# Row-sum reciprocals of an attention kernel: spread over partitions by DMAs through DRAM in place of TensorE transposes

## The chip, the cores and the metric

One Trainium2 chip, one core. The time is the device time of one execution in microseconds (us). The kernel before was run three times: median 697.52 us, from 696.82 to 697.78.

## The reference

The input x has shape 2 x 1024 x 128. It is normalised to xn; a causal attention of 16 heads of 64 and a mixture of 64 experts (top 3 of them for each token) both read xn, and the result is x + attention * silu(experts). The part around the change is the attention:

```python
q = jnp.einsum('ahe,bce->bach', W_Q, x)
k = jnp.einsum('ahe,bce->bach', W_K, x)
v = jnp.einsum('ahe,bce->bach', W_V, x)
scores = jnp.einsum('bach,baCh->bacC', k, q)
masked = jnp.where(causal, scores, jnp.float32(-MASK_VAL))
attn = jax.nn.softmax(masked / np.float32(np.sqrt(D_HEAD)), axis=-1)
z = jnp.einsum('bacC,baCh->bach', attn, v)
out = jnp.einsum('aeh,bach->bce', W_O, z)
```

The softmax's division is done late: the exponentials are multiplied with v first, and z is then scaled by the reciprocal of each row's sum.

## The kernel before, in words

The 16 heads go in 8 pairs. Each engine runs a body for each pair: first (pair 0), second (1), mid (2 to 6, one loop), last (7), and end, which holds what pair 7 leaves over. A body has 32 steps. Step s takes item s, a tile of 128 rows: batch b = s // 16, row tile i = (s % 16) // 2, head h = s % 2. TensorE makes the item's scores (L597 to L600), VectorE their minimum (L1026), ScalarE the exponentials and the row sums (L766). TensorE transposes the exponentials of the item of two steps before (L612), and ScalarE (L785) and VectorE (L1041) copy them to probsT. The scores of an item wait for the exponentials of two items before.

Between these stand the "uses" of two PSUM banks, ps_m, which alternate. Tables written out by hand (FIRST, MIDDLE, FINAL, L91 to L117) say in which step which use comes; all engines follow them in order. MIDDLE serves second and mid, and end in part. The uses are the projections q, k, v of the next scores, the expert layer in four pieces (tok, up, hidT, down), and for each (b, g), where g is a group of four row tiles, three uses: rsum, pv and out.

- The reciprocals of eight row sums per partition are made by VectorE (L1047) in steps 8, 16 and 24 for (0, 0), (0, 1) and (1, 0), and in step 0 of the next body for (1, 1). ScalarE widens each to 64 columns (rec_wide, L792).
- rsum (L635 to L643): four transposes on TensorE turn rec_wide so that the reciprocal of a row lies along the columns in all 64 partitions of its head; ScalarE copies the bank to rec_rows (L821).
- pv (L644 to L663): v times probsT, on TensorE, 16 or 32 matmuls; VectorE multiplies the bank by rec_rows into z_sb (L1070).
- out (L664 to L671): z times W_O, on TensorE; VectorE adds it to s_acc (L1079).

hidT (L683) transposes the hidden layer of an expert pair after ScalarE's Gelu. A mid body computes five Gelus in one go in step 2 (L844 to L851), with a table load before and after.

SyncE issues the plain DMAs from one queue, in an order of its own (L395 to L479): load_heads (weights of the next pair), load_up 2 (tokens and first weights of an expert pair), load_wo after out(1, 1), then, after both halves of k of b = 1, stack(1), twelve copies of 128 KB that put the halves of q and k for the scores of b = 1 in place (L353 to L360). After up(0) and up(1) come load_up 3 and 4, then results_out for five expert pairs (L430: one store and four loads each, 25 issues), then, after k of b = 0, stack(0) for the next body, and load_up 0 and 1 after up(3) and up(4).

GpSimd scatters the tokens to the experts in 48 indirect DMAs (L521) once the routing is known, and gathers the results in 48 more (L530) once every expert result is stored; the last of these is down(6) of step 11 of the last body (L447 to L449). VectorE then sums, and multiplies into the output.

Of the kernel before, what the change touches and what calls it, by code (L numbers as in the profile page):

```python
# [49 lines left out]
P = 128  # L50
# [28 lines left out]
def chunk_plan():  # L79
# [31 lines left out]
    1: [("tok", 5), ("q", 1, 0), ("rsum", 1, 1)], 3: [("tok", 6), ("pv", 1, 1), ("hidT", 0)], 4: [("up", 5)],  # L111
# [3 lines left out]
    14: [("rsum", 0, 0)], 15: [("pv", 0, 0)], 19: [("rsum", 0, 1)], 21: [("v", 1, 1)], 23: [("pv", 0, 1)],  # L115
    25: [("out", 0, 0)], 27: [("rsum", 1, 0)], 30: [("pv", 1, 0)], 31: [("out", 1, 0), ("out", 0, 1)],
# [3 lines left out]
def misc_plan(kind):  # L120

    def has(use):
        left = use[0] in ("rsum", "pv", "out") and use[1:] == (1, 1)
        return {"second": use[0] not in ("hidT", "down"), "end": left}.get(kind, True)

    table = {"first": FIRST, "last": FINAL}.get(kind, MIDDLE)
    steps = {s: [use for use in uses if has(use)] for s, uses in table.items()}
    number = {use: n for n, use in enumerate(use for s in sorted(steps) for use in steps[s])}
    return steps, number
# [18 lines left out]
          ("end", 4): [("sum", 3), ("finish", 3)]}  # L148
# [11 lines left out]
def build(nc, x, wq, wk, wv, wo, gate_w, gate_b, w1, b1, w2, b2, out):  # L160
    slots = nc.dram_tensor("slots_dram", [E * CAP, D], F32).ap()
    results = nc.dram_tensor("results_dram", [E * CAP, D], F32).ap()
# [4 lines left out]
    with ExitStack() as ctx:  # L167
# [40 lines left out]
        rec_wide = sb("rec_wide", [P, 2, 2 * GRP, DH])  # L208
# [82 lines left out]
        rec_ready = sem("rec_ready")  # L291
# [49 lines left out]
        def _(sp):  # L341
# [19 lines left out]

            def load_up(pair, e):
# [32 lines left out]
            def body(p, kind):  # L395
# [8 lines left out]

                if kind == "end":
                    return
# [49 lines left out]
                if kind == "last":  # L456

                    sp.wait_ge(stacked[1], 192 * (p + 1))
                    sp.dma_start(x_late, x_v).then_inc(x_again, 16)
                    return  # L460
                if own:
                    for e in (3, 4):
                        sp.wait_ge(*up_done[e - 3])
                        load_up(first_pair + e, e)
                for e in range(MID_FFN):
                    results_out(e)

                for i in range(2):
                    sp.wait_ge(*k_done[0, i])
                sp.wait_ge(scores_ready, scored_half)  # L470
# [65 lines left out]
        def _(pe):  # L536
# [45 lines left out]
            def body(p, kind):  # L582
# [33 lines left out]
                def misc_use(use):  # L616
# [18 lines left out]
                    if what == "rsum":  # L635
                        _, b, g = use

                        pe.wait_ge(rec_ready, 4 * p if b and g else 4 * p + 2 * b + g + 1)
                        for i in range(GRP):
                            last = pe.transpose(  # L640
                                o[:, P * i:P * i + P],
                                rec_wide[:, g, 2 * i:2 * i + 2, :].rearrange("p h d -> p (h d)"), ident[:, :])
                        return last  # L643
# [67 lines left out]
        def _(act):  # L711
# [42 lines left out]
            def body(p, kind):  # L754
# [34 lines left out]
                def widen(p, b, g):  # L789

                    act.wait_ge(rec_made, 4 * p + 2 * b + g + 1)
                    act.activation(rec_wide[:, g, :, :], row_rec[:, g, :, :].to_broadcast([P, 2 * GRP, DH]),  # L792
                                   ACT.Copy).then_inc(rec_ready, 1)

                def consume(use):
# [14 lines left out]
                    elif what == "rsum":  # L810
                        _, b, g = use

                        if (b, g) == (1, 0):
                            wait_misc_done(act, p, kind, ("pv", 0, 0))
                        elif (b, g) == (0, 1) and kind != "first":
                            wait_misc_done(act, p, kind, ("pv", 1, 1))
                        elif kind != "first":
                            for i in range(2):
                                act.wait_ge(misc_done[i], uses_before(p, kind, i))
                        wait_misc_ready(act, p, kind, use)  # L820
                        act.activation(rec_rows[:, g, :], ps_m[bank][:, :], ACT.Copy).then_inc(misc_done[bank], 1)  # L821
# [8 lines left out]
                for s in range(ITEMS):  # L830
# [6 lines left out]
                    if s == 0 and kind != "first":  # L837
                        widen(p - 1, 1, 1)
# [3 lines left out]
                    if s and s % 8 == 0 and kind != "end":  # L842
# [301 lines left out]
```

## Time and profile before

| | |
|---|---|
| median of three runs | 697.52 us |
| span of the profiled execution, first to last instruction | 696.7 us |
| TensorE busy, 4888 matmuls | 630.2 us, 90% |
| VectorE busy | 443.5 us, 64% |
| ScalarE busy | 435.8 us, 63% |
| GpSimd busy | 100.1 us, 14% |
| granted TensorE clock, mean | 0.965 |
| DMA packets, bytes | 66,068, 85.82 MB |
| DMA packets under 512 bytes | 10,280 |

Busy time is what the profiler recorded for the instructions of an engine. Matmuls overlap in the pipeline, so the time that one takes away from the others is the distance between two starts and not its duration. The clock is given as a share of full speed, 2.4 GHz; the other level is 1.2 GHz.

### The profile page before, as it was taken

To read this page: it belongs to the slowest core of one execution; us is meant where nothing else is said; L and a number is where in the kernel's file an instruction comes from. 1 tells how busy PE (TensorE), PEld (TensorE's weight loads), DVE (VectorE), ACT (ScalarE), POOL (GpSimd) and SP (SyncE) were. 2 spreads that over 40 slices of the span, in tenths; PEclk is the share of its full clock that TensorE was granted. 3 is DMA by queue.
4 is the path that set the end of the run, shared out by engine and by line. 5 is a ranking of instruction groups with operands and counts; after the bars stand their busy time and mean duration, and the time that the engine had idled before them with its cause. 6 is when DMAs were issued, how large, how long until landed. Compare 5 with 4: busy or idle time off the path is not lost.

```text
span 696.7 us, 15188 instructions
## 1 busy us (share of the span) xinstructions
PE 630.2 (90%) x4888; PEld 407.9 (59%) x4888; DVE 443.5 (64%) x834; ACT 435.8 (63%) x1032; POOL 100.1 (14%) x113
## 2 busy tenths in 40 slices
PE   3688998299999999999999999999999999998980
PEld 1555565155667756666667756666667756575540
DVE  7589574165756758475756758475756758466783
ACT  3365664256587656866587656866587756877540
POOL 2001777200000000000000000000000000017773
PEclk9699999589999999999999999999999999999995
DMA  3604140545650577145750477145750477126223
GB/s 98 205 1 99 38 119 16 149 102 172 169 177 18 129 217 212 60 115 149 191 174 18 125 231 197 57 121 145 191 172 21 124 230 189 45 82 180 52 54 83
DMA packets 66068, 85.82 MB, mean 123 GB/s; under 512 B 10280, under 2 KB 31164, under 8 KB 66032
## 3 DMA queue, kind: packets, MB, share of 16 engines
q1 hardware_dynamic: 62960, 80.84, 42.3%
q0 software_dynamic: 3072, 4.52, 2.6%
q8 instruction: 20, 0.33, 0.2%
q14 instruction: 16, 0.13, 0.1%
HBM read 53.54 MB, written 8.39 MB: 89 GB/s over the span
## 4 chain that ended last, share of the span: by engine, by line
PE 69%; POOL 12%; DVE 8%; issue 6%; DMA 2%; ACT 2%; POOLq 1%; SPq 0%; DVEq 0%; ACTq 0%
PE ps_t L612 14%; PE ps_m L661 14%; PE ps_s L597 8%; PE ps_s L598 7%; POOL slots_dram L521 6%; PE ps_m L680 5%; PE ps_m L693 5%; PE ps_m L554 4%; POOL w_sb L530 4%; PE ps_m L669 3%; PE ps_m L686 3%; PE ps_m L558 2%; POOL b_sb L530 2%; DVE row_min L1026 2%; PE ps_s L600 2%
## 5 line engine op out<-in xcount | busy, mean ns | idle before, releaser
L766 ACT ACTIVATE probs<-ps_s,row_min 128x128 f32<-128x128 f32 (+7 forms) x256 | 190.0, 742 | 221.0 <-DVE row_min L1026 218.7
L1026 DVE TENSOR_REDUCE row_min<-ps_s 128x1 f32<-128x128 f32 (+7 forms) x256 | 190.9, 754 | 58.8 <-PE ps_s L600 55.4
L612 PE MATMUL ps_t<-ident,probs 128*128 128x128 f32 x1152 | 177.9, 279 | 8.6 <-DVE probsT L1041 5.7
L612 PEld LDWEIGHTS ps_t<-ident,probs 128*128 128x128 f32 x1152 | 124.5, 142 | 32.0 <-issue 8.8
L597 PE MATMUL ps_s<-q_hl,k_hh 128*128 128x512 f16 (+3 forms) x384 | 127.7, 333 | 13.0 <-ACT probs L766 8.7
L661 PE MATMUL ps_m<-probsT,v_sb 128*64 128x512 f32 (+3 forms) x768 | 130.9, 490 | 0.3 <-ACT probsT L785 0.3
L598 PE MATMUL ps_s<-q_hl,k_ll 128*128 128x512 f16 (+3 forms) x384 | 121.8, 330 | 0.0
L785 ACT ACTIVATE probsT<-ps_t 128x128 f32<-128x128 f32 (+3 forms) x256 | 110.8, 433 | 2.6 <-PE ps_t L612 1.8
L530 POOL DMA_INDIRECT w_sb<-results_dram,from_slot x36 | 36.2, 1004 | 507.6 <-DMA results_dram<-y_sb 496.9
L661 PEld LDWEIGHTS ps_m<-probsT,v_sb 128*64 128x64 f32 x768 | 52.8, 137 | 77.6 <-issue 68.1
L1041 DVE COPY probsT<-ps_t 128x512 f32<-128x512 f32 x128 | 87.4, 683 | 6.2 <-PE ps_t L612 6.0
L901 DVE SCALAR_TENSOR_TENSOR parts<-ps_m,parts 128x512 f16<-128x512 f32 x64 | 42.1, 687 | 58.1 <-ACT parts L733 58.1
L597 PEld LDWEIGHTS ps_s<-q_hl,k_hh 128*128 128x128 f16 x384 | 38.3, 100 | 64.0 <-issue 24.0
L1070 DVE TENSOR_TENSOR z_sb<-ps_m,rec_rows 128x512 f32<-128x512 f32 x32 | 22.0, 689 | 64.4 <-PE ps_m L661 64.3
L600 PE MATMUL ps_s<-mask,ident_b 128*128 128x128 bf16 x256 | 56.8, 222 | 0.0
L521 POOL DMA_INDIRECT slots_dram<-xn,to_slot x48 | 46.8, 976 | 62.0 <-issue 62.0
L554 PE MATMUL ps_m<-xT_hl,w_hl 128*128 128x512 f16 x192 | 50.9, 395 | 2.1 <-DVE parts L901 1.3
L766 ACT ACTIVATION_READ_ACCUMULATOR probs<-ps_s,row_min 128x1 f32 x256 | 50.8, 198 | 0.0
L598 PEld LDWEIGHTS ps_s<-q_hl,k_ll 128*128 128x128 f16 x384 | 38.1, 99 | 20.8 <-issue 1.1
L733 ACT ACTIVATE parts<-ps_m 128x512 f16<-128x512 f32 x64 | 36.2, 604 | 4.8 <-PE ps_m L554 4.6
L669 PE MATMUL ps_m<-w_o,z_sb 128*128 128x128 f32 x256 | 34.4, 279 | 2.3 <-issue 2.3
L669 PEld LDWEIGHTS ps_m<-w_o,z_sb 128*128 128x128 f32 x256 | 30.9, 192 | 7.4 <-DVE tokT L1083 4.9
(94 smaller groups left out, 585.2 us busy)
## 6 DMA issues: line engine op xcount, KB each, us to landing
w_sb<-w_in SPq DMA_DIRECT2D x32, 512.0 KB, 3.7
w_sb<-w_in SPq DMA_DIRECT2D x64, 256.0 KB, 2.9
q_hl<-parts SPq DMA_DIRECT2D x64, 128.0 KB
k_hh<-parts SPq DMA_DIRECT2D x64, 128.0 KB
k_ll<-parts SPq DMA_DIRECT2D x64, 128.0 KB
b_sb<-b_in SPq DMA_DIRECT2D x64, 128.0 KB, 3.7
slots_dram<-w_sb SPq DMA_DIRECT2D x4, 512.0 KB, 4.1
tok<-slots_dram SPq DMA_DIRECT2D x32, 64.0 KB, 2.0
```

What stands on the lines that cost most here:

```text
L521: pool.indirect_dma_start(slots, bass.IndirectOffsetOnAxis(ap=to_slot[:, n:n + 1], axis=0), xn[:, t, :], None, bounds_check=E * CAP - 1, o ...
L530: pool.indirect_dma_start(gathered[t // GRP][:, t % GRP, k, :], None, results, bass.IndirectOffsetOnAxis(ap=from_slot[:, n:n + 1], axis=0) ...
L554: last = pe.matmul(ps_m[bank][:, :], w, x[:, at:at + W4], start=(m == 0), stop=(m == 2))
L597: pe.matmul(o, k_hh[b][:, h, rows], q_hl[b][:, h, cols], start=True, stop=False)
L598: last = pe.matmul(o, k_ll[b][:, h, rows], q_hl[b][:, h, cols], start=False, stop=not has_diagonal)
L612: last = pe.transpose(ps_t[n % 2][:, P * (j % GRP):P * (j % GRP) + P], probs[:, t % SLOTS, P * j:P * j + P], ident[:, :])
L661: last = pe.matmul(o[DH * h:DH * h + DH, off:W4], v_sb[b][:, j, DH * h:DH * h + DH], probsT[g][:, h, j, off:W4], start=(j == 0), stop=(j = ...
L669: last = pe.matmul(o[:, P * i:P * i + P], z_sb[:, g, P * i:P * i + P], w_o[:, :], start=True, stop=True)
L766: act.activation(probs[:, t % SLOTS, 0:n], ps_s[t % 2][:, 0:n], ACT.Exp, bias=row_min[:, t % 4:t % 4 + 1], scale=-1.0, accum_out=row_sum[: ...
L785: act.activation(probsT[g][:, h, GRP * g:i + 1, P * (i % GRP):P * (i % GRP) + P], ps_t[n % 2][:, 0:P * m].rearrange("p (a b) -> p a b", b= ...
L1026: dve.tensor_reduce(row_min[:, t % 4:t % 4 + 1], ps_s[t % 2][:, 0:P * (i + 1)], AX_X, ALU.min).then_inc(min_ready, 1)
L1041: dve.tensor_copy(probsT[1][:, h, 0:GRP, P * (i % GRP):P * (i % GRP) + P], ps_t[n % 2][:, :].rearrange("p (a b) -> p a b", b=P)).then_inc( ...
```

## The change

The steps rsum go, and with them the widening on ScalarE, the four transposes on TensorE and ScalarE's copy to rec_rows. In their place SyncE issues a function spread for each (b, g): it waits for the reciprocals, writes those of each head to a DRAM tensor of 512 floats (two DMAs, 512 elements of 4 bytes each, turned on the way), waits for both, and reads each row back broadcast over 64 partitions into rec_rows (two DMAs). VectorE's product into z_sb waits for these DMAs instead of rsum's copy; the next reciprocals of the same buffer wait for an earlier spread's writes. pv(1, 1) moves from step 2 to step 4 of MIDDLE, behind hidT(0), out(1, 1) from step 4 to 6, and the last sum of the end from step 4 to 6. In SyncE's order, spread of the former pair's (1, 1) stands first in a body, (0, 0) behind load_wo, (0, 1) between load_up 3 and load_up 4, and (1, 0) between results_out and stack(0). In the last body (0, 0) stands ahead of the stores of results 2 to 6.

```diff
 MIDDLE = {
-    1: [("rsum", 1, 1)], 2: [("pv", 1, 1)], 4: [("out", 1, 1), ("hidT", 0)], 5: [("q", 1, 0), ("q", 1, 1)],
-    7: [("down", 0), ("hidT", 1)], 8: [("tok", 0)], 9: [("tok", 1), ("down", 1), ("hidT", 2)],
+    4: [("hidT", 0), ("pv", 1, 1)], 5: [("q", 1, 0), ("q", 1, 1)],
+    6: [("out", 1, 1)], 7: [("down", 0), ("hidT", 1)], 8: [("tok", 0)], 9: [("tok", 1), ("down", 1), ("hidT", 2)],
...
-    13: [("hidT", 4), ("v", 1, 0)], 14: [("rsum", 0, 0), ("up", 0)], 15: [("pv", 0, 0)],
-    16: [("out", 0, 0), ("v", 1, 1)], 17: [("rsum", 0, 1)], 19: [("tok", 2), ("up", 1)], 20: [("down", 4)],
+    13: [("hidT", 4), ("v", 1, 0)], 14: [("up", 0)], 15: [("pv", 0, 0)],
+    16: [("out", 0, 0), ("v", 1, 1)], 19: [("tok", 2), ("up", 1)], 20: [("down", 4)],
...
-    26: [("rsum", 1, 0), ("k", 0, 1)], 27: [("pv", 1, 0)], 28: [("up", 3)], 29: [("tok", 4), ("v", 0, 0)],
+    26: [("k", 0, 1)], 27: [("pv", 1, 0)], 28: [("up", 3)], 29: [("tok", 4), ("v", 0, 0)],
...
-          ("end", 4): [("sum", 3), ("finish", 3)]}
+          ("end", 6): [("sum", 3), ("finish", 3)]}
...
+    recs = nc.dram_tensor("recs_dram", [B, 2, 2, W4], F32).ap()
...
+            def spread(n, b, g):
+
+                n = n if isinstance(n, int) else sp.snap(sp.to_reg(n))
+                wait = n + 1
+                sp.wait_ge(rec_made, wait)
+                for h in range(2):
+                    sp.dma_start(recs[b, g, h, :].rearrange("(i c) -> c i", c=P),
+                                 row_rec[:, g, :, 0].rearrange("p (i h) -> p h i", h=2)[:, h, :],
+                                 allow_slow_non_contiguous=True).then_inc(rec_out, 16)
+                sp.wait_ge(rec_out, 32 * wait)
+                for h in range(2):
+                    sp.dma_start(rec_rows[DH * h:DH * h + DH, g, :],
+                                 recs[b, g, h:h + 1, :].to_broadcast([DH, W4])).then_inc(rec_in, 16)
...
+                if kind != "first":
+                    spread(4 * p - 1, 1, 1)
...
                     load_wo(p)
+                spread(4 * p, 0, 0)
...
+                if own:
+                    sp.wait_ge(*up_done[0])
+                    load_up(first_pair + 3, 3)
+                spread(4 * p + 1, 0, 1)
...
                 if own:
-                    for e in (3, 4):
-                        sp.wait_ge(*up_done[e - 3])
-                        load_up(first_pair + e, e)
+                    sp.wait_ge(*up_done[1])
+                    load_up(first_pair + 4, 4)
                 for e in range(MID_FFN):
                     results_out(e)
 
+                sp.wait_ge(*done(("pv", 0, 0)))
+                spread(4 * p + 2, 1, 0)
                 for i in range(2):
                     sp.wait_ge(*k_done[0, i])
+                sp.wait_ge(*done(("pv", 0, 1)))
...
-                def widen(p, b, g):
-
-                    act.wait_ge(rec_made, 4 * p + 2 * b + g + 1)
-                    act.activation(rec_wide[:, g, :, :], row_rec[:, g, :, :].to_broadcast([P, 2 * GRP, DH]),
-                                   ACT.Copy).then_inc(rec_ready, 1)
...
+                    if kind != "first" or b:
+                        dve.wait_ge(rec_out, 32 * (4 * p + 2 * b + g - 1))
...
-                        wait_misc_done(dve, p, kind, ("rsum", b, g))
+                        dve.wait_ge(rec_in, 32 * (4 * p if b and g else 4 * p + 2 * b + g + 1))
```

## Rows read from the trace of the kernel before

**Rows 1.** Busy by engine (PE, PEld, DVE, ACT, POOL), clock, DMA share, GB/s.
```profile
300.00:400.00 100.00, 100.00 (x815) 66.42 (x814) 65.60 (x111) 68.41 (x166) 0.00 (x0) 1.00 0.50 134
```

**Rows 2.** Chain of waits in order of time: start, us, what.
```profile
356.37 5.74 PE ps_m L661 x32
...
434.65 5.74 PE ps_m L661 x32
...
622.05 1.53 DMA results_dram<-y_sb
...
686.11 2.52 DMA w_sb<-results_dram,from_slot
```

**Rows 3.** Busy time by engine in two stretches of 4 us, second body.
```profile
120.00:124.00 4.00, 1.22 (x9) 0.74 (x9) 2.27 (x5) 2.92 (x8) 2.92 (x3) 0.85 0.05 10
...
140.00:144.00 4.00, 4.00 (x20) 3.01 (x19) 2.83 (x4) 1.39 (x4) 0.00 (x0) 0.59 0.02 7
```

**Rows 4.** Groups of instructions by line: the transposes and the widening.
```profile
L792 ACT ACTIVATE rec_wide<-row_rec 128x512 f32<-128x512 f32 x32 | 20.2, 632 | 0.0
L640 PE MATMUL ps_m<-ident,rec_wide 128*128 128x128 f32 x128 | 19.5, 275 | 0.0
```

**Rows 5.** Timeline of TensorE in one middle body: start, us, what.
```profile
364.45 0.33 PE L597 MATMUL ps_s<-q_hl,k_hh 128*128 128x384 f16 x1
...
365.05 1.46 PE L554 MATMUL ps_m<-xT_hl,w_hl 128*128 128x512 f16 x6
...
386.25 0.60 PE L640 MATMUL ps_m<-ident,rec_wide 128*128 128x128 f32 x4
386.78 1.08 PE L680 MATMUL ps_m<-w_sb,tokT 128*64 128x512 f32 x4
...
395.56 0.60 PE L640 MATMUL ps_m<-ident,rec_wide 128*128 128x128 f32 x4
395.99 0.27 PE L597 MATMUL ps_s<-q_hl,k_hh 128*128 128x256 f16 x1
...
423.48 0.82 PE L612 MATMUL ps_t<-ident,probs 128*128 128x128 f32 x6
```

**Rows 6.** Timeline of ScalarE, step 2 of that body.
```profile
356.75 0.47 ACT L766 ACTIVATE probs<-ps_s,row_min 128x256 f32<-128x256 f32 x1
...
357.50 1.28 ACT L851 ACT_TABLE_LOAD   x1
358.80 2.71 ACT L851 ACTIVATE hid<-hid 128x512 f32<-128x512 f32 x5
```

**Rows 7.** DMA queue (packets, MB, share of 16 engines); landings of results_dram.
```profile
q1 hardware_dynamic: 62960, 80.84, 42.3%
...
DMA to landing us min/median/max: 1.5/2.6/4.0
```

**Rows 8.** Timeline of SyncE's queue in that body.
```profile
398.98 0.34 SPq L364 DMA_DIRECT2D tok<-slots_dram  x1
...
416.32 0.47 SPq L376 DMA_DIRECT2D b_sb<-b_in  x1
418.89 2.42 SPq L359 DMA_DIRECT2D q_hl<-parts  x4
...
423.91 2.54 SPq L359 DMA_DIRECT2D k_ll<-parts  x4
```

**Rows 9.** Timeline of VectorE in that body.
```profile
393.41 0.19 DVE L1047 RECIPROCAL row_rec<-row_sum 128x8 f32<-128x8 f32 x1
...
411.31 0.19 DVE L1047 RECIPROCAL row_rec<-row_sum 128x8 f32<-128x8 f32 x1
...
420.19 0.68 DVE L1070 TENSOR_TENSOR z_sb<-ps_m,rec_rows 128x512 f32<-128x512 f32 x1
...
422.09 0.68 DVE L1041 COPY probsT<-ps_t 128x512 f32<-128x512 f32 x1
```

**Rows 10.** Busy time and DMA share, as rows 1, in 416 to 418.
```profile
416.00:418.00 2.00, 2.00 (x15) 1.29 (x15) 0.52 (x1) 2.00 (x5) 0.00 (x0) 1.00 0.79 236
```

More of the change, by code:

```diff
@@ L110 @@
 FINAL = {
-    1: [("tok", 5), ("q", 1, 0), ("rsum", 1, 1)], 3: [("tok", 6), ("pv", 1, 1), ("hidT", 0)], 4: [("up", 5)],
+    1: [("tok", 5), ("q", 1, 0)], 3: [("tok", 6), ("pv", 1, 1), ("hidT", 0)], 4: [("up", 5)],
     5: [("hidT", 1)], 6: [("down", 0), ("q", 1, 1), ("k", 1, 0)], 7: [("down", 1), ("hidT", 2), ("hidT", 3)],
@@ L114 @@
     10: [("down", 4), ("hidT", 5), ("hidT", 6)], 11: [("down", 5), ("down", 6), ("k", 1, 1)], 12: [("v", 1, 0)],
-    14: [("rsum", 0, 0)], 15: [("pv", 0, 0)], 19: [("rsum", 0, 1)], 21: [("v", 1, 1)], 23: [("pv", 0, 1)],
-    25: [("out", 0, 0)], 27: [("rsum", 1, 0)], 30: [("pv", 1, 0)], 31: [("out", 1, 0), ("out", 0, 1)],
+    15: [("pv", 0, 0)], 21: [("v", 1, 1)], 23: [("pv", 0, 1)],
+    25: [("out", 0, 0)], 30: [("pv", 1, 0)], 31: [("out", 1, 0), ("out", 0, 1)],
 }
@@ L122, in has @@
     def has(use):
-        left = use[0] in ("rsum", "pv", "out") and use[1:] == (1, 1)
+        left = use[0] in ("pv", "out") and use[1:] == (1, 1)
         return {"second": use[0] not in ("hidT", "down"), "end": left}.get(kind, True)
@@ L207, in build @@
         row_rec = sb("row_rec", [P, 2, 2 * GRP, 1])
-        rec_wide = sb("rec_wide", [P, 2, 2 * GRP, DH])
         probsT = [sb(f"probsT{g}", [P, 2, GRP * (g + 1), W4]) for g in range(2)]
@@ L290, in build @@
         rec_made = sem("rec_made")
-        rec_ready = sem("rec_ready")
+        rec_out = sem("rec_out")
+        rec_in = sem("rec_in")
         t_ready = sem("t_ready")
@@ L459, in body @@
                     sp.dma_start(x_late, x_v).then_inc(x_again, 16)
+                if own:
+                    sp.wait_ge(*up_done[0])
+                    load_up(first_pair + 3, 3)
+                spread(4 * p + 1, 0, 1)
+                if kind == "last":
+                    sp.wait_ge(*done(("pv", 0, 0)))
+                    spread(4 * p + 2, 1, 0)
+                    sp.wait_ge(*done(("pv", 0, 1)))
                     return
                 if own:
-                    for e in (3, 4):
-                        sp.wait_ge(*up_done[e - 3])
-                        load_up(first_pair + e, e)
+                    sp.wait_ge(*up_done[1])
+                    load_up(first_pair + 4, 4)
                 for e in range(MID_FFN):
                     results_out(e)
+                sp.wait_ge(*done(("pv", 0, 0)))
+                spread(4 * p + 2, 1, 0)
                 for i in range(2):
                     sp.wait_ge(*k_done[0, i])
+                sp.wait_ge(*done(("pv", 0, 1)))
                 sp.wait_ge(scores_ready, scored_half)
@@ L634, in misc_use @@
                         return last
[L635 to L643, printed above, removed]
                     if what == "pv":
@@ L809, in consume @@
                         values(b, i, bank)
[L810 to L821, printed above, removed]
                     elif what == "hidT":
@@ L836, in body @@
                         chunk(p, s - 2)
-                    if s == 0 and kind != "first":
-                        widen(p - 1, 1, 1)
                     if s == GATE_STEP and kind == "first":
@@ L841, in body @@
                         act.activation(gate[:, :, :], gate[:, :, :], ACT.Exp).then_inc(gate_exp, 1)
-                    if s and s % 8 == 0 and kind != "end":
-                        widen(p, (s - 8) // 16, (s - 8) // 8 % 2)
                     for e in GELUS.get(kind, {}).get(s, ()):
```

6 rows, old and new, of the table FIRST are left out of this document.

## The prediction

> **What bounds the kernel now.** I read the views in this order: busy time by stretch, the chain of waits in order of time, then the timelines of one middle body on TensorE, ScalarE, SyncE and VectorE. Between 300 and 400 us TensorE is busy without a gap at the full clock of 2.4 GHz, while VectorE and ScalarE are busy two thirds [rows 1]: there a us taken from TensorE is a us gained, and a us in which it waits is a us lost. The chain shows the period: the pv product of (1, 1) starts at 356.37 and again at 434.65, so a middle body takes 78.3 us, and five follow each other [rows 2]. The same chain shows where this ends. The last result of the expert layer is stored from 622.05; from there 48 gathers by GpSimd run one behind the other until 686.11 [rows 2], and they wait for no attention work. So what counts is the time until that store: the second body, five middle ones and eleven steps of the last. The first body ends in idle time, as the scatter comes late: TensorE is busy 1.22 of the 4 us from 120 [rows 3], so nothing saved before that counts.
>
> **What it removes.** 32 times four transposes on TensorE, a widening and a copy on ScalarE. By duration the 128 transposes are 19.5 us [rows 4], but they overlap in the pipeline; their cost is the distance from the first of four to what comes next: 386.25 to 386.78 and 395.56 to 395.99, so 0.53 and 0.43 [rows 5]. Four of them at 0.48 give 1.9 us in a middle body, 9.5 us in five. The 32 widenings (0.63 us each [rows 4]) and the copies cost ScalarE time that it has to spare; I count them at nothing, except that the widening of step 0 stands ahead of the Gelus, which come 0.5 us earlier without it.
>
> **A moved step: hidT(0) ahead of pv(1, 1).** Now pv(1, 1) runs in step 2 for 5.74 us [rows 2], and while it does, ScalarE loads the Gelu table and computes five Gelus: exponential of step 2 at 356.75, table at 357.50, Gelus from 358.80, 2.71 us for five or 0.54 each [rows 6]. With the change hidT(0) comes first in step 4 and needs the first Gelu, and pv is queued behind it. TensorE arrives there at 356.37 - 0.50 (transposes gone) + 0.6 for step 4 (364.45 to 365.05 [rows 5]) + 0.4 for the smaller step 3 = 356.9. The first Gelu ends at 358.80 + 0.54 - 0.5 = 358.84. TensorE waits 2.0 us per middle body, which is the whole gain. The cover was the pv product itself.
>
> **The added transfers.** Each spread is four transfers on SyncE's queue: two that write 512 elements of 4 bytes each to DRAM, a wait for them, two that read them back over 64 partitions. No row shows a transfer of 4-byte pieces. Bounds for the first pair: from below a transfer's quickest landing here, 1.5 us, plus 0.6 for the second issue, 2.1 us; from above, the queue's mean packet: 42.3% of 16 engines for 696.7 us over 62,960 packets is 75 ns, at 64 packets per engine 4.8 us more, 6.9 in all [rows 7]. I take 30 ns a packet, under half the mean, as a 4-byte packet carries next to nothing of the mean's 1,284 bytes: 2.1 + 1.9 = 4.0 us. For the second pair 0.6 + 1.5 to 0.6 + 4.0 us; I take 0.6 + 2.0 = 2.6, between the quickest and the median landing of 2.6 [rows 7].
>
> The Trainium skill (DMA: Bandwidth & Descriptors, Rules for kernel authors) speaks against such a transfer: a non-contiguous last dimension becomes one descriptor per element. The same page (Anatomy of one DMA) fits, for transfers issued by GpSimd, a fixed 2.0 us each plus bytes over bandwidth; worked out as an estimate, the two stages would take 2.6 and about 2.9 us, 1.1 us less together than my sum, and the forecast would be some 5.5 us lower. The landings of 1.5 to 4.0 us [rows 7] surround that fixed figure; no row yet shows the price per element.
>
> **Where a spread is late.** SyncE is one queue. After load_up 4 (398.98) it issues the stores and loads of results_out, 25 issues, until 416.32 + 0.47 = 416.8 [rows 8]. Only then comes spread (1, 0), though its reciprocal was made at 411.31 [rows 9]. With the change load_up 4 also stands behind spread (0, 1): reciprocal made by 393.6 [rows 9], 0.3 for registers and semaphores, 4.0, 1.1 for two more issues = 399.0, against 398.98 - 0.43: 0.4 us late. So rec_rows of (1, 0) lands at 416.8 + 0.4 + 0.3 + 0.5 (loads still in flight: the engines are 0.79 busy from 416 to 418 [rows 10]) + 4.0 + 2.6 = 424.6. The product z for which VectorE will wait started at 420.19 [rows 9]. Behind it in VectorE's queue stand the minimum of step 28 and the copy that ends at 422.77 [rows 9]; TensorE's transposes of step 29 need that copy and start at 423.48 [rows 5]. The margin is 0.7, less 0.4 since TensorE comes earlier: z may start at 420.5. TensorE waits 4.1 us. Bounds: landing at 416.8 + 0.3 + 2.1 + 2.1 = 421.3, wait 0.8; or, with the upper prices, load_up 4 late by 3.3 and 1.2 us of backlog, 433.1 and 12.6.
>
> **Hidden.** Spread (0, 0) is issued after step 8 and used in step 15, (0, 1) after step 16 for step 23: 6 to 8 steps of 2.4 us cover 7 us. Spread (1, 1): its reciprocal comes in step 0, about 2 us into a body; ahead of it on SyncE stand the two load_ups for that body, whose data hold the engines a few us more, so that I estimate 2 + 2 + 0.3 + 6.6 = 11 us into the body, while pv(1, 1) ends at about 6.2 (start of hidT by the rows above, 358.8 against a body's start near 352.7) + 0.5 + 5.7 = 12.4; cover gone, it adds its excess. The stack of q and k for b = 0, issued from 418.89 to 426.45 [rows 8], now stands behind spread (1, 0) and starts near 423; it lands near 432.6, and the next scores come at 434.7 with TensorE's wait. Were that wait shorter, this transfer would be late next. The wait for rec_out ahead of a reciprocal is met a spread earlier. In the last body results are stored behind spread (0, 0): up to 0.5 us late, as much as the one removed transposition before it saves. After that store the gathers cover all, the later end step too.
>
> **Sum.** Per middle body -1.9 + 2.0 + 4.1 = +4.2 us, five times +21. The second body has no results to store, so SyncE is free earlier: between -1.3 (three rsums) and +4; I take +1. Last body 0. The profiled execution spans 696.7 us, 0.8 below the median of the runs, 697.5. 697.5 + 22 = **719.5 us**.
>
> **The rivals.**
> *All transfers hidden, the gain kept (0.15).* If the Gelu wait and the wait for rec_rows both came to nothing, TensorE's saving would stand: 5 x 1.9 + 1.3 + 0.5 = 11.3 us, 686. For it speaks TensorE's full occupation [rows 1]; against it SyncE's 416.8, from which two dependent stages would have to land within 3.7 us of each other's start. The point at which it decides is z at 420.5.
> *The two cancel (0.08).* The transfers come in time or SyncE gets through its issues sooner, but hidT(0) waits: -1.9 + 2.0 per body, 697.
> *Elements are dear, or the clock falls (0.12).* At 75 ns a packet the wait for rec_rows is 9 to 12 us, +45 to +60. Or the new waits lower the clock: TensorE, scarcely busy from 120, was granted 0.85 on the mean of those 4 us, and from 140 to 144 still 0.59, half speed being 1.2 GHz, though it was busy again for all of the 4 us [rows 3]. Half speed for 6 us of a body costs 3 us: +15, 735.
> My forecast has 0.65.
>
> **How the numbers follow.** A measurement of this kernel can tell about 0.2%, 1.4 us. Faster: the first rival and part of the second, 0.19. Same: the core of the second, 0.05. Slower: the rest, 0.76. The forecast's own range is 702 (lower prices: +0.9 per body) to 742. With both signs possible I reach down to 694, leaving out 0.14 below, and up to 742, leaving out 0.06 above.
>
> **What would show it.** In a middle body of the changed kernel: a period near 82.5 us; hidT's transposes waiting about 2 us for a Gelu; VectorE's z of (1, 0) waiting not for TensorE but for a transfer into rec_rows; TensorE's transposes of step 29 waiting for VectorE's copy; SyncE waiting for the written reciprocals once ahead of load_up 4 and once behind its 25 issues. Packets up by about 33,000, nearly all under 512 bytes. Wrong would be: a period of 76.4, or pairs that land in under 2 us each.

## The result, and the profile after

The changed kernel takes 845.91 us (median of four runs, 844.22 to 849.82) against 697.42 for the kernel before (696.82 to 697.78): 1.2132 times as long, with a 95% interval of 1.2099 to 1.2165. Slower, as forecast, but by 148 us and not by 22; the time lies far outside the range that was given. The profiled execution spans 845.5 us, its mean granted clock is 0.907.

The page of the changed kernel: busy time by engine, what the DMA engines carried, and the first group of instructions by line (busy us and mean ns, then VectorE's idle time ahead of it and what ended most of that).

```profile
PE 654.3 (77%) x4760; PEld 412.7 (49%) x4760; DVE 444.5 (53%) x834; ACT 409.2 (48%) x968; POOL 100.5 (12%) x113
...
DMA packets 104980, 94.34 MB, mean 112 GB/s; under 512 B 45096, under 2 KB 65980, under 8 KB 104944
...
L1069 DVE TENSOR_TENSOR z_sb<-ps_m,rec_rows 128x512 f32<-128x512 f32 x32 | 22.1, 691 | 197.3 <-DMA rec_rows<-recs_dram 161.6
```

128 matmuls are gone and TensorE is still busy 24 us longer than the 630.2 of before, at a granted clock of 0.907 and not 0.965 on the mean; the rest of the time added is waiting. There are 34,816 more packets under 512 bytes; the other 4,096 new ones are the reads, 64 rows of 2,048 bytes for each head. The Trainium skill (DMA: Bandwidth & Descriptors, Rules for kernel authors) has a strided last dimension as one descriptor per element; the trace agrees, since 32 spreads of 1,024 elements are 32,768. What that costs is not their number, as the runs below show.

The waits of the changed kernel, of the engines and then of SyncE's queue (in total, how often, the longest):

```profile
DVE z_sb L1069 <- DMA rec_rows<-recs_dram: 161.6, 14, 19.8
PE ps_t L640 <- DVE probsT L1038: 92.2, 18, 18.7
...
SPq L374 <- DMA recs_dram<-row_rec: 250.8, 29, 11.8
SPq L369 <- DVE row_rec L1046: 61.6, 21, 17.2
```

SyncE, one queue, stands still for 250.8 us of the span until reciprocals are written. One middle body on that queue, which answers to [rows 8]:

```profile
414.73 0.94 SPq L369 DMA_DIRECT2D recs_dram<-row_rec  x2
423.29 1.11 SPq L374 DMA_DIRECT2D rec_rows<-recs_dram  x2
...
436.79 0.94 SPq L369 DMA_DIRECT2D recs_dram<-row_rec  x2
447.50 1.11 SPq L374 DMA_DIRECT2D rec_rows<-recs_dram  x2
448.72 2.45 SPq L360 DMA_DIRECT2D q_hl<-parts  x4
...
459.81 0.94 SPq L369 DMA_DIRECT2D recs_dram<-row_rec  x2
469.93 1.11 SPq L374 DMA_DIRECT2D rec_rows<-recs_dram  x2
471.26 0.41 SPq L379 DMA_DIRECT2D tok<-slots_dram  x1
...
488.61 0.48 SPq L391 DMA_DIRECT2D b_sb<-b_in  x1
489.33 0.94 SPq L369 DMA_DIRECT2D recs_dram<-row_rec  x2
497.58 1.12 SPq L374 DMA_DIRECT2D rec_rows<-recs_dram  x2
499.13 2.39 SPq L360 DMA_DIRECT2D q_hl<-parts  x4
```

From the first write's issue to the first read's: 8.6, 10.7, 10.1 and 8.3 us for (1, 1), (0, 0), (0, 1) and (1, 0). I call this distance stage one. Behind it stand stack(1), load_up 4 with all 25 issues of the results, and stack(0). VectorE and TensorE in the same body, which answer to [rows 9] and [rows 5]:

```profile
428.03 0.69 DVE L1069 TENSOR_TENSOR z_sb<-ps_m,rec_rows 128x512 f32<-128x512 f32 x1 [9.63 <-DMA rec_rows<-recs_dram]
...
502.00 0.69 DVE L1069 TENSOR_TENSOR z_sb<-ps_m,rec_rows 128x512 f32<-128x512 f32 x1 [15.97 <-DMA rec_rows<-recs_dram]
```
```profile
419.35 0.75 PE L705 MATMUL ps_m<-ident,hid 128*128 128x128 f32 x4 [1.33 <-ACT hid L848]
...
428.78 0.82 PE L582 MATMUL ps_m<-xT_hl,w_hl 128*128 128x512 f16 x3 [1.58 <-DVE z_sb L1069]
431.51 1.15 PE L688 MATMUL ps_m<-w_o,z_sb 128*128 128x128 f32 x8 [1.09 <-DVE parts L898]
...
458.16 0.23 PE L625 MATMUL ps_s<-q_hl,k_hh 128*128 128x128 f16 x1 [1.46 <-DMA k_ll<-parts]
...
504.35 1.54 PE L640 MATMUL ps_t<-ident,probs 128*128 128x128 f32 x6 [14.79 <-DVE probsT L1038]
...
513.38 0.22 PE L625 MATMUL ps_s<-q_hl,k_hh 128*128 128x128 f16 x1
```

The five waits in brackets and one of 0.31 for an exponential are 20.6 us; the last row is the first of the next body. The table of stretches for this body and its last fifth (columns as in [rows 1]):

```profile
415.20:515.40 100.20, 79.57 (x598) 50.37 (x597) 50.39 (x84) 50.96 (x121) 0.00 (x0) 0.93 0.45 119
...
500.00:515.40 15.40, 11.05 (x85) 8.45 (x85) 10.96 (x17) 7.83 (x17) 0.00 (x0) 0.76 0.85 225
```

TensorE is busy 79.6 us where 78.3 - 1.9 = 76.4 were to be expected: 3.2 us more. So this body of 100.3 us is 78.3 - 1.9 + 20.6 + 3.2, to 0.1. Of the 3.2, some 1.5 are the clock, granted at 0.76 of 2.4 GHz on the mean behind the long wait: from the transposes of step 29 to the next body's first scores it takes 9.03 us (504.35 to 513.38) with no wait between, and before it took 7.50 (423.48 [rows 5] to 430.98). Another 1.1 is the removal, which gave less than its 1.9 (e2 below), and 0.5 the moved steps, beside their waits (busy 78.80 and not 78.28 in e1).

What holds the queue in stage one is, in the spread looked at here, not data. From 440 to 448 us SyncE waits for writes issued at 436.79, and the DMA engines are idle (last columns: DMA share and GB/s):

```profile
438.00:440.00 2.00, 2.00 (x22) 1.56 (x19) 0.35 (x2) 1.83 (x5) 0.00 (x0) 1.00 0.14 1
440.00:442.00 2.00, 2.00 (x18) 1.57 (x15) 1.81 (x3) 1.06 (x4) 0.00 (x0) 1.00 0.00 0
...
446.00:448.00 2.00, 2.00 (x28) 1.46 (x25) 1.64 (x4) 1.32 (x3) 0.00 (x0) 1.00 0.00 0
```

Where the 149 us between the two profiled spans stand: the last expert result is stored at 763.32 and not at 622.05 [rows 2], 141.3 later, and what follows takes 82.2 instead of 74.7 us, 7.5 more. The 141.3 can be divided by where TensorE's first scores of a body start. In the kernel before, the first middle body, the fourth (used above) and the last:

```profile
196.13 0.22 PE L597 MATMUL ps_s<-q_hl,k_hh 128*128 128x128 f16 x1
...
430.98 0.22 PE L597 MATMUL ps_s<-q_hl,k_hh 128*128 128x128 f16 x1
...
587.54 0.22 PE L597 MATMUL ps_s<-q_hl,k_hh 128*128 128x128 f16 x1
```

In the changed kernel, the first middle body and the last:

```profile
212.32 0.22 PE L625 MATMUL ps_s<-q_hl,k_hh 128*128 128x128 f16 x1
...
720.13 0.22 PE L625 MATMUL ps_s<-q_hl,k_hh 128*128 128x128 f16 x1
```

16.2 are lost by the end of the second body, 116.4 in the five middle bodies (507.8 us and not 391.4; from 97.8 to 104.2 each), and 8.7 in the last body up to the store. In the 8.7 SyncE waits from 750.60 to 759.31 for spread (0, 0) and stores the last result 3.3 us after VectorE has made it. Inside the 7.5 stands a gather's landing in the chain of waits, beside writes that SyncE issued at 776.49 and waited for until 789.64; the one in [rows 2] took 2.52 us. On the median of 36 gathers a landing took 5.9 us in place of 2.7.

```profile
780.88 9.46 DMA w_sb<-results_dram,from_slot
```

### The profile page after: what moved, and what is told of

Same layout as the page of the kernel before. It is cut to its first block, busy times and chain, and to the rows that moved or that the text cites. A ratio compares the mean times of both kernels' runs of the same rounds, so it can differ in the third digit from the quotient of the medians.

```text
span 845.5 us, 14975 instructions
## 1 busy us (share of the span) xinstructions
PE 654.3 (77%) x4760; PEld 412.7 (49%) x4760; DVE 444.5 (53%) x834; ACT 409.2 (48%) x968; POOL 100.5 (12%) x113
## 2 busy tenths in 40 slices
DMA packets 104980, 94.34 MB, mean 112 GB/s; under 512 B 45096, under 2 KB 65980, under 8 KB 104944
## 4 chain that ended last, share of the span: by engine, by line
DMA 31%; PE 22%; SPq 17%; issue 11%; DVE 10%; POOL 5%; ACT 2%; DVEq 0%; POOLq 0%; ACTq 0%
DMA recs_dram<-row_rec 23%; PE ps_t L640 5%; POOL slots_dram L549 5%; DMA rec_rows<-recs_dram 4%; SPq L360 4%; SPq L391 3%; SPq L388 3%; DVE row_min L1023 3%; PE ps_m L688 2%; PE ps_s L625 2%; PE ps_m L680 2%; SPq L374 2%; PE ps_s L626 2%; SPq L510 2%; PE ps_m L586 2%
## 5 line engine op out<-in xcount | busy, mean ns | idle before, releaser
L640 PE MATMUL ps_t<-ident,probs 128*128 128x128 f32 x1152 | 188.5, 290 | 97.8 <-DVE probsT L1038 92.2
L640 PEld LDWEIGHTS ps_t<-ident,probs 128*128 128x128 f32 x1152 | 131.1, 148 | 129.0 <-DVE probsT L1038 79.4
L625 PE MATMUL ps_s<-q_hl,k_hh 128*128 128x512 f16 (+3 forms) x384 | 131.2, 342 | 25.4 <-ACT probs L785 13.5
L1069 DVE TENSOR_TENSOR z_sb<-ps_m,rec_rows 128x512 f32<-128x512 f32 x32 | 22.1, 691 | 197.3 <-DMA rec_rows<-recs_dram 161.6
L626 PE MATMUL ps_s<-q_hl,k_ll 128*128 128x512 f16 (+3 forms) x384 | 124.9, 339 | 0.0
L582 PE MATMUL ps_m<-xT_hl,w_hl 128*128 128x512 f16 x192 | 53.0, 402 | 16.8 <-DVE z_sb L1069 13.0
L688 PE MATMUL ps_m<-w_o,z_sb 128*128 128x128 f32 x256 | 38.2, 298 | 15.2 <-issue 10.1
L688 PEld LDWEIGHTS ps_m<-w_o,z_sb 128*128 128x128 f32 x256 | 34.2, 209 | 21.6 <-issue 16.7
```

Source lines behind the costliest of these rows:

```text
L582: last = pe.matmul(ps_m[bank][:, :], w, x[:, at:at + W4], start=(m == 0), stop=(m == 2))
L625: pe.matmul(o, k_hh[b][:, h, rows], q_hl[b][:, h, cols], start=True, stop=False)
L626: last = pe.matmul(o, k_ll[b][:, h, rows], q_hl[b][:, h, cols], start=False, stop=not has_diagonal)
L640: last = pe.transpose(ps_t[n % 2][:, P * (j % GRP):P * (j % GRP) + P], probs[:, t % SLOTS, P * j:P * j + P], ident[:, :])
L688: last = pe.matmul(o[:, P * i:P * i + P], z_sb[:, g, P * i:P * i + P], w_o[:, :], start=True, stop=True)
```

## The experiments

Theory, from the profile: most of the loss is stage one, written in pieces of 4 bytes, and SyncE's queue carries it to everything behind. Rivals: the moved steps; the number of pieces, whatever their place; the order on the queue alone.

**e1_steps_only: the kernel before with the moved steps alone.**
```diff
-    1: [("rsum", 1, 1)], 2: [("pv", 1, 1)], 4: [("out", 1, 1), ("hidT", 0)], 5: [("q", 1, 0), ("q", 1, 1)],
-    7: [("down", 0), ("hidT", 1)], ...
+    1: [("rsum", 1, 1)], 4: [("hidT", 0), ("pv", 1, 1)], 5: [("q", 1, 0), ("q", 1, 1)],
+    6: [("out", 1, 1)], 7: [("down", 0), ("hidT", 1)], ...
```


> The kernel before, rsum, widening and copy kept, with the moved uses of the change alone (hidT(0) ahead of pv(1, 1) in step 4, out(1, 1) in step 6, the last sum of the end in step 6). Theory: hidT(0) waits for the first Gelu, 2.0 us in each of five middle bodies, so the period goes from 78.3 to about 80.3 and the time to about 707.5. Rival (the moved uses cost nothing, all of the loss is the transfers): 697.5, period 78.3.

Measured: 716.46 us, 1.0247 (1.0230 to 1.0264); a body of 81.4 us in three of five and of 83.0 and 83.3 in the others, where the granted clock was 0.98 on the mean. The move costs 3.2 us a body, with the lower clock 4.7 to 5.0, and not 2.0. TensorE's timeline in one body of 81.4:
```profile
447.33 0.34 PE L597 MATMUL ps_s<-q_hl,k_hh 128*128 128x384 f16 x1 [0.61 <-ACT probs L766]
...
449.44 0.74 PE L686 MATMUL ps_m<-ident,hid 128*128 128x128 f32 x4 [1.33 <-ACT hid L851]
...
459.45 1.15 PE L669 MATMUL ps_m<-w_o,z_sb 128*128 128x128 f32 x8 [0.70 <-DVE parts L901]
```
The wait for the Gelu is there (1.33), with one ahead of it (0.61), as pv no longer covers ScalarE, and one behind (0.70).

**e2_no_rsum: the kernel before without rsum and widening.** The division by the row sums is left out (rec_rows holds ones): the most that could be won.
```diff
-    1: [("rsum", 1, 1)], 2: [("pv", 1, 1)], ...
+    2: [("pv", 1, 1)], ...
...
+            pool.memset(rec_rows[:, :, :], 1.0)
...
-                        wait_misc_done(dve, p, kind, ("rsum", b, g))
```


> The kernel before without rsum, widening and copy, and without anything in their place: z is multiplied by a constant, so the division by the row sums is left out. Steps of all other uses as before. It is the ceiling of the change. Theory (TensorE bounds the middle bodies): 4 x 0.48 = 1.9 us less per middle body, 76.4, and 686 in all. Rival (another wait takes its place, such as the stacks or the row minima): less than 4 us gained.

Measured: 692.94 us, 0.9915 (0.9898 to 0.9931); a body of 77.45, so 0.83 us saved and not 1.9. Its busy time from 300 to 400 us:
```profile
300.00:400.00 100.00, 99.73 (x798) 64.56 (x795) 66.12 (x113) 64.50 (x157) 0.00 (x0) 1.00 0.50 142
```
Even with no step moved, the next operands are not there sooner. Where the second removed group of [rows 5] stood, the step that took 0.28 us from scores to transposes (395.99 to 396.27) takes 0.52 here; from the transposes ahead of the gap to the scores two steps behind it 3.32 us go by (391.51 to 394.83), and 3.31 did (394.68 to 397.99), so that this removal gave nothing:
```profile
392.39 0.27 PE L598 MATMUL ps_s<-q_hl,k_hh 128*128 128x256 f16 x1
...
392.91 0.33 PE L613 MATMUL ps_t<-ident,probs 128*128 128x128 f32 x1
```

**e3_pieces16 and e4_half: larger pieces, and half as many.** e3 writes the four reciprocals of a row of partitions as one 16-byte piece and does not turn them, so their order in rec_rows is wrong; e4 writes only the first half of each row and reads it twice, so that half of the rows get another row's reciprocal.
```diff
-                    sp.dma_start(recs[b, g, h, :].rearrange("(i c) -> c i", c=P),
-                                 row_rec[:, g, :, 0].rearrange("p (i h) -> p h i", h=2)[:, h, :],
-                                 allow_slow_non_contiguous=True).then_inc(rec_out, 16)
+                    sp.dma_start(recs[b, g, h, :].rearrange("(c i) -> c i", c=P),
+                                 row_rec[:, g, GRP * h:GRP * h + GRP, 0]).then_inc(rec_out, 16)
```


> The changed kernel, but each of the two writes of a spread stores four neighbouring reciprocals per partition as one piece of 16 bytes, not turned: 128 pieces instead of 512, same bytes, same waits, same reads back. The reciprocals land in other columns, so the result is not the reference's. Theory (stage one is paid per piece, about 0.1 us for each of 64 pieces per DMA engine on top of 2.1 us): stage one falls from 8 to 10 us to about 3.7, the period from about 100 to 83, the time to 715 to 735. Rival (a fixed price of such a round trip to DRAM, whatever the number of pieces): stage one stays at 8 to 10 us and the time at 846.

> The changed kernel, but each write of a spread stores 256 elements of 4 bytes instead of 512; the two reads fetch that half twice, so half of the rows are scaled by another row's reciprocal. Theory (paid per piece): stage one 2.1 + 32 x 0.1 = about 5.3 us, time 735 to 775, between the changed kernel and the one with pieces of 16 bytes. Rival (a fixed price): stage one 8 to 10 us, 846.

Measured: e3 729.43 us, 1.0438 (1.0416 to 1.0460); e4 838.95, 1.2005 (1.1981 to 1.2029). Pieces of 16 bytes, a quarter as many, are worth 116 of the 148 us. The theory of a price per piece fell: half the pieces saved 7 us.

**e5_apart, e6_read4, e9_pitch16: what of the 4-byte pieces is dear.** e5 writes the same pieces, each 64 bytes from the next, into a tensor that is not read; the reads fetch a constant row. e9 does the same 16 bytes apart. e6 reads pieces of 4 bytes as the change does, but writes them unturned, so that the four of a partition stand side by side; the order is wrong as in e3.
```diff
+    apart = nc.dram_tensor("apart_dram", [B, 2, 2, W4, 16], F32).ap()
...
-                    sp.dma_start(recs[b, g, h, :].rearrange("(i c) -> c i", c=P),
+                    sp.dma_start(apart[b, g, h, :, 0].rearrange("(i c) -> c i", c=P),
```


> The changed kernel, but the 512 elements of each write go to DRAM addresses 64 bytes apart instead of 4; the reads fetch a row of ones written once at the start, so the division by the row sums is left out. Number of pieces (512 of 4 bytes per write), waits and queues as in the change. The two runs before say that neither the bytes nor the number of pieces sets stage one: 256 pieces took 8.7 us, 128 pieces of 16 bytes 2.9. Theory (4-byte writes that fall next to each other in DRAM wait for one another): stage one falls to 3 to 5 us, the time to 730 to 760. Rival (any 4-byte write to DRAM is slow, or the turned pattern is): stage one stays at 8 to 10 us, the time near 845.

> The changed kernel, but only the reading side of a write is in pieces of 4 bytes (every second reciprocal of a partition); they land as one run of 16 bytes per partition, not turned, so the result is not the reference's. Theory (the price is on DRAM's side, where neighbouring 4-byte writes meet): stage one about 3 us and 729 us, as with pieces of 16 bytes on both sides. Rival (the price is the 4-byte pieces read from the chip's memory, or their number): stage one 8 to 10 us, 846.

> As the run with elements 64 bytes apart, but 16 bytes apart (512 pieces of 4 bytes per write; the reads fetch a row of ones, so the division by the row sums is left out). If what counts is how many 4-byte writes fall into one stretch of 64 bytes, four instead of 16 give a stage one of about 2.9 + 7 x 3/15 = 4.3 us. If only direct neighbours count, about 2.9 as at 64 bytes. If any two within the same stretch are as slow as 16, 8 to 10.

Measured: 736.77, 838.87 and 749.56 us (one run each). VectorE's and TensorE's timeline in e5 show where a body waits now, z and the transposes of step 29 behind spread (1, 0), while z of (1, 1) has its rows and waits only for the product:
```profile
444.14 0.69 DVE L1073 TENSOR_TENSOR z_sb<-ps_m,rec_rows 128x512 f32<-128x512 f32 x1 [4.74 <-DMA rec_rows<-recs_dram]
...
468.64 0.69 DVE L1073 TENSOR_TENSOR z_sb<-ps_m,rec_rows 128x512 f32<-128x512 f32 x1 [7.49 <-PE ps_m L684]
```
```profile
446.48 1.50 PE L644 MATMUL ps_t<-ident,probs 128*128 128x128 f32 x6 [3.56 <-DVE probsT L1042]
```
SyncE's queue in e5 and in e9, one spread:
```profile
391.59 0.94 SPq L370 DMA_DIRECT2D apart_dram<-row_rec  x2
394.13 1.11 SPq L375 DMA_DIRECT2D rec_rows<-recs_dram  x2
```
```profile
354.63 0.95 SPq L370 DMA_DIRECT2D apart_dram<-row_rec  x2
359.43 1.12 SPq L375 DMA_DIRECT2D rec_rows<-recs_dram  x2
```

Stage one of all 32 spreads of each kernel, read off SyncE's timeline as above:

| kernel | pieces a spread | bytes, and where | stage one, median (lowest to highest), us | packets |
|---|---|---|---|---|
| the change | 1,024 | 4, side by side | 10.0 (7.4 to 13.2) | 104,980 |
| e4 | 512 | 4, side by side | 8.7 (7.4 to 10.8) | 92,692 |
| e6 | 1,024 | 4, side by side, unturned | 8.8 (7.6 to 15.2) | 104,980 |
| e9 | 1,024 | 4, every 16 bytes | 4.7 (4.0 to 9.7) | 104,996 |
| e5 | 1,024 | 4, every 64 bytes | 2.9 (2.3 to 6.6) | 104,996 |
| e3 | 256 | 16, side by side | 2.9 (1.9 to 6.4) | 80,404 |
| e7, below | 32 | 128 | 2.2 (2.2 to 7.3) | 73,237 |

As many packets of the same size cost 10.0, 4.7 or 2.9 us, by their distance in DRAM alone: 4, 16 or 64 bytes, which is 16, 4 or 1 of them in 64 bytes. (The stretch of DRAM that a row covers grows with the distance; the two were not tried apart.) Four in 64 bytes are not slow as such: e3's 16-byte pieces lie like that and took 2.9, with a quarter as many pieces as e9. The order in which neighbours are written changes little (e6, whose expectation missed: its writes were cut into 4-byte pieces again, as the packets show). The Trainium skill (DMA: Bandwidth & Descriptors, Specifications) has transfers below 512 bytes go through a read-modify-write; by that alone e3, e5 and e7 would be slow as well, and with 2.2 to 2.9 us they lie within the 1.5 to 4.0 us in which results land [rows 7]; the measurement decides. Why neighbours are slow no run here shows.

**e10_old_steps: the change with the steps of before.**
```diff
-    4: [("hidT", 0), ("pv", 1, 1)], 5: [("q", 1, 0), ("q", 1, 1)],
-    6: [("out", 1, 1)], 7: [("down", 0), ("hidT", 1)], ...
+    2: [("pv", 1, 1)], 4: [("out", 1, 1), ("hidT", 0)], 5: [("q", 1, 0), ("q", 1, 1)],
+    7: [("down", 0), ("hidT", 1)], ...
```


> The changed kernel with its 4-byte writes, but with the uses in the steps of the kernel before (pv(1, 1) in step 2, out(1, 1) and hidT(0) in step 4). Theory: the moved steps cost 3.2 us per middle body by themselves, but here they cover part of the late transfer of (1, 1): moved back, z of (1, 1) waits some 3 us longer instead, and the time stays between 835 and 855. Rival (their cost adds whatever the transfers do): 830 or less.

Measured: 905.54 us, 1.2976 (1.2946 to 1.3006): a miss in the other direction. The waits of z for rec_rows rise from 161.6 to 204.3 us. So the move that costs 18 us by itself (e1) saves 60 beside so slow a spread. It puts pv(1, 1) two steps later; that this is why was not tried apart.

**e7_turn: large pieces that are in the right order.** VectorE turns 32 x 32 blocks, so that a row of 128 bytes leaves each of eight partitions in four writes; the steps are those of before.
```diff
-                for h in range(2):
-                    sp.dma_start(recs[b, g, h, :].rearrange("(i c) -> c i", c=P), ...
+                for q in range(4):
+                    sp.dma_start(recs[b, g, :, :].rearrange("h (i q r) -> q (h i) r", i=GRP, q=4)[q, :, :],
+                                 rec_t[32 * q:32 * q + 8, g, :]).then_inc(rec_out, 16)
...
+                    dve.transpose(rec_t[:, g, :], row_rec[:, g, :]).then_inc(rec_made, 1)
```


> The changed kernel with the reciprocals turned on VectorE first (one 32x32 transpose of 128x32 elements per spread), so that four writes per spread store pieces of 128 bytes, and with the uses in the steps of the kernel before (pv(1, 1) in step 2, out(1, 1) and hidT(0) in step 4). Nothing is left out. Theory: stage one about 3.7 us (1.8 for three more issues, 1.9 to land); period from 84.8 (pieces of 16 bytes) less 3.2 (the moved steps, as the first run measured) plus 0.8 = 82.4; time about 717. z of (1, 0) still waits some 5 us for rec_rows. Rival (the moved steps only cover what the transfers cost anyway, so moving them back gives nothing): 729 or more.

Measured: 718.11 us (714.87 to 721.28), 1.0270 (1.0217 to 1.0324). Even at 2.2 us for stage one, z of (1, 0) still waits 3.6 us and the transposes of step 29 wait 2.4, as its spread stands behind the 25 issues.

**e8_turn_mid: e7 with spread (1, 0) between the third and the fourth expert pair's results.**
```diff
                 for e in range(MID_FFN):
+                    if e == 3:
+                        sp.wait_ge(*done(("pv", 0, 0)))
+                        spread(4 * p + 2, 1, 0)
                     results_out(e)
```


> The kernel with the reciprocals turned on VectorE (pieces of 128 bytes, steps of the kernel before), and spread (1, 0) issued between the third and the fourth expert pair of results_out instead of behind the fifth. Nothing is left out. Theory: the wait of z of (1, 0) for rec_rows, 3.6 us in a middle body, and the wait of TensorE behind it go, as rec_rows lands near 418 on the time axis of the kernel before, ahead of 420.2; stack(0) comes 2.3 us later, inside its margin of 2.8. Period from 81.9 to 77.5 to 78.3; time 693 to 699, within 0.7% of the kernel before, because the ceiling measured without rsum is 0.85%. Rival (stack(0) or the loads held back become the next wait): period 79.5 or more, time 705 or more.

Measured: 712.54 us (707.92 to 713.62; the profiled run took 708.32), 1.0202 (1.0177 to 1.0227), a body of 80.0: a miss. z of (1, 0) waits no longer; now z of (1, 1) waits 7.9 us. SyncE's queue shows what it stands behind:
```profile
435.80 0.42 SPq L383 DMA_DIRECT2D tok<-slots_dram  x1
...
438.77 1.32 SPq L372 DMA_DIRECT2D recs_dram<-rec_t  x4
442.56 1.10 SPq L378 DMA_DIRECT2D rec_rows<-recs_dram  x2
```

**e11_turn_up and e12_turn_up3: e8 with load_up 0 and 1 of the next body behind spread (1, 1); in e12 pv(1, 1) also in step 3 and out(1, 1) in step 5.**
```diff
                 if kind != "last":
                     sp.wait_ge(w_split, split)
                     load_heads(p + 1)
...
+                if left:
+                    load_up(first_pair, 0)
+                    load_up(first_pair + 1, 1)
...
                 stack(0)
-                if own:
-                    for e in (0, 1):
-                        sp.wait_ge(*up_done[3 + e])
-                        load_up(first_pair + MID_FFN + e, e)
```


> The turned 128-byte pieces and the spread of (1, 0) among the stores, as in the run before, and load_up 0 and 1 of the next body issued behind spread (1, 1) and load_heads in place of ahead of them. Theory (the writes of (1, 1) were late because the data of the two load_ups lay ahead of them on the DMA engines): written in about 2.2 us after the issue in place of 3.8, read rows about 1.6 us earlier, z of (1, 1) waits no more or under 1 us after its product, out(1, 1) no longer costs TensorE 1.7 us; period 80.0 - 1.7 = 78.3, time 712.5 - 5 or 6 x 1.7 = 703 (701 to 706). Rival (the two stages are too long for (1, 1) whatever lies ahead, or the loads of the expert layer now come late): z still waits over 3 us or tok(0) waits for its load; 708 or more. In neither is it below 697.5, since up to 0.8 us a body is all that leaving the division out gave.

> As e11_turn_up, and pv(1, 1) in step 3 in place of 2, out(1, 1) in step 5 in place of 4, the last sum of the end in step 6. z of (1, 1) has one step (2.4 us) more. If z is in time in e11 already, nothing is gained and TensorE loses some of the cover of the Gelus in step 2: 703 to 708. If z still waits in e11, this gives back what that costs TensorE: below e11 by 3 to 9 us, but not below 697.5.

Measured: e11 708.93 us, 1.0149 (1.0130 to 1.0168); e12 716.13, 1.0250 (1.0232 to 1.0267). In e11 no z of a middle body waits for rec_rows, and the last three middle bodies are 78.0 us each (the first two 79.9 and 79.2). But the last body's first tok waits 9.4 us for its load, which the moved lines had made late there. In e12 the later steps only cost: out(1, 1), now behind q, waits 1.3 us for a copy.

**e13_turn_last and e14_turn_down: e11 with the last body's loads ahead again; in e14 three pairs' second weights are loaded behind stack(0).**
```diff
+                if kind == "last":
+                    for e in (0, 1):
+                        bank, count, _ = misc(p - 1, "mid", ("up", 3 + e))
+                        sp.wait_ge(misc_done[bank], count + 1)
+                        load_up((p - 1) * MID_FFN + e, e)
                 if kind != "first":
                     spread(4 * p - 1, 1, 1)
```


> As e11_turn_up, but in the last body load_up 0 and 1 are issued ahead of spread (1, 1) again, as in the kernel before; only the middle bodies issue them behind it. Theory (what is left over 697.5 in e11 is not the price of the reciprocals' way through DRAM but the 9.4 us in which tok(5) of the last body waited for its load): that wait falls to 1.5 us or less, the middle bodies keep their 78.0, and the time is 709 - 8 to 9.4 = 700 (698 to 702). Rival (the way through DRAM still costs some us outside the middle bodies): the store of the last expert result does not move by more than 4 us, 705 or more.

> As e13_turn_last, and the loads of the second weights for the expert pairs 2 to 4 are issued behind stack(0) in place of ahead of it, so that SyncE has 12 issues (about 7 us) fewer ahead of spread (1, 0) and stack(0). Theory (the rest is SyncE's queue): the waits of TensorE for k_ll go, 2.1 us in the first middle body and 0.3 in each of the others; period 77.5 to 77.8, time 2 to 4 us under e13: 696 to 699, at the time of before or a little under it. Rival (the moved loads' data then lie ahead of the writes of spread (1, 1), as the load_ups' did in e8): z of (1, 1) waits over 3 us again, period 79 or more, 704 or more.

Measured: e13 700.69 us (12 runs) against 698.57 (17 runs), 1.0033 (1.0021 to 1.0045); e14 707.99 (the profiled run took 714.14), 1.0136 (1.0119 to 1.0154). TensorE's timeline in e13, the pv products of (1, 1) of three middle bodies:
```profile
354.92 5.81 PE L689 MATMUL ps_m<-probsT,v_sb 128*64 128x512 f32 x32
...
432.96 5.81 PE L689 MATMUL ps_m<-probsT,v_sb 128*64 128x512 f32 x32
...
511.02 5.81 PE L689 MATMUL ps_m<-probsT,v_sb 128*64 128x512 f32 x32
```
78.0 us each, a quarter of a us under the 78.3 of [rows 2]. What e13 still loses stands outside these: 1.9 us for k_ll as the second middle body begins, 1.2 and 1.8 us for loads in the last one. e14 missed, with a body of 78.4: SyncE's next spread of (1, 1) now stood behind the twelve moved issues, which end at 438.0:
```profile
437.51 0.48 SPq L395 DMA_DIRECT2D b_sb<-b_in  x1
438.61 1.32 SPq L372 DMA_DIRECT2D recs_dram<-rec_t  x4
```
z of (1, 1) waited for rec_rows again (6.6 us in that body), and the last body's first tok 8.0 us. No version that divides by the row sums beat the kernel before.

## Why the prediction was right or wrong

**The bound and the direction: right.** TensorE's waits in the middle bodies and the store of the last expert result set the time; the store came 141 us later. That a us taken from TensorE is a us gained did not hold, as the next point shows.

**Removal, -1.9 a body: mis-sized.** Distances between starts came nearer than the 19.5 us of durations, but only 0.83 us a body came through (e2). TensorE "busy without a gap" did not mean that the next operands were ready earlier.

**hidT(0) ahead of pv(1, 1), +2.0: right in its mechanism, too small.** 1.33 us for the Gelu, 2.6 with the waits before and behind, 3.2 in all (e1). The step had counted one wait, where pv had covered three.

**The added transfers, 4.0 and 2.6: the step that failed.** Stage one measures 10.0 us on the median, and not 4.0. The bound was wrong in kind: its upper end, 6.9, took the mean packet for the dearest, and the value inside it counted packets, while at the same count their distance in DRAM decides. For the same packets 64 bytes apart 4.0 would have been too much (2.9). The estimate from the fixed cost in the Trainium skill (DMA: Bandwidth & Descriptors, Anatomy of one DMA), 2.6 for this stage, missed further. Stage two, 2.6, is about 3.7: the reads land 2.7 to 6.0 us after their issue, 3.2 on the median, with half a us for the second issue.

**Where a spread is late: the mechanism right, the size 14.8 and not 4.1.** Spread (1, 0) stood behind the 25 issues, z waited for rec_rows, the copy behind it for z, the transposes of step 29 for the copy, as the rows of 502.00 and 504.35 show. The step's own upper end was 12.6, or 12.7 a body and some 64 us in five, which the range up to 742 left out.

**Hidden: wrong, by the same price.** At 8 to 11 us a spread, (0, 0) pushed stack(1) until TensorE waited 1.46 for k_ll, (0, 1) put load_up 4 and so all results 10 us back, and z of (1, 1) waited 9.63. The working itself held at a small price: in e5, with the change's steps and 2.9 us, these three cost TensorE nothing, z of (1, 0) waits 4.7 and TensorE 3.6, where the forecast had 4.1 for TensorE. Its body is still 85.8 us and not 82.5, for the two terms above and a lower clock behind the wait (1.50 us for transposes that took 0.82 [rows 5]). The stack that the forecast puts behind spread (1, 0) is stack(0), for the next body, and not the one for b = 1; the times it worked with are those of stack(0).

**Second and last body, +1 and 0: wrong.** 16.2 us up to the end of the second, 8.7 in the last up to the store, 3.3 of them the result that waited behind spread (0, 0) in place of "up to 0.5". After the store, "the gathers cover all" failed by 7.5 us, as the spreads stretched both a gather's landing and the attention of the last body.

**The rivals.** "Elements are dear, or the clock falls" was the case, with both its halves: 16 us of wait for z of (1, 0) and some 1.5 us of a lower clock in the body shown. Its first price, +45 to +60, was still worked out from the mean packet and only from (1, 0), and the range stopped short of it; its second, 3 us a body, was too high. "The two cancel" is nearly what the turned form of e13 reaches, but in another way: there hidT(0) does not wait. The gain of the first rival, 11.3 us, does not exist, since without the reciprocals' way at all (e2) it is 0.85%, some 6 us.

## What to carry to other kernels

A transfer whose like no row of the trace shows has no upper bound from the mean of other packets; measure it by itself before its place in a queue is argued about. Turn small data on chip until what is written to DRAM lies in runs, here 128 bytes; where 4-byte writes stay, 64 bytes from one to the next cost 2.9 us here and side by side 10.0. A wait in a shared DMA queue is paid by everything that is issued behind it, and when one late transfer is mended the next in the queue takes its place: from e7 to e13 it was (1, 0), then (1, 1), then the last body's loads.

## What the runs showed of the hardware

1,024 writes of 4 bytes to neighbouring DRAM addresses took 10.0 us on the median (7.4 to 13.2) until SyncE saw them done, and in the spread shown the DMA engines had no work for most of that time (share 0.00 from 440 to 448 us); 16 and 64 bytes from one to the next gave 4.7 and 2.9 us, and half as many pieces at the spacing of 4 bytes 8.7. Beside such writes the gathers of another queue landed in 5.9 us on the median and not in 2.7, with the writes 64 bytes apart in 3.0. Four small writes of 8 x 128 bytes were issued in 1.3 us (e8, 438.77), two of the scattered ones in 0.94, so that splitting the transfer by partitions cost SyncE 0.4 us.
